# A two-layer gated cross-attention and feed-forward kernel: token loads on two queues, first queries stored per half, second queries among the first score products

**Profile.** The page is one execution under the profiler, slowest core; times in us unless marked ns, Lnnn a source line. Parts: engine busy times, 40 slices in busy tenths (PEclk is TensorE's granted clock), DMA queues, the critical chain, the costliest instruction groups (busy, mean ns, idle before and its releaser), DMA issues.

```text
span 724.8 us, 10165 instructions
## 1 busy us (share of the span) xinstructions
PE 674.2 (93%) x3612; PEld 331.3 (46%) x3628; DVE 549.9 (76%) x1201; ACT 417.2 (58%) x538; POOL 162.7 (22%) x243
## 2 busy tenths in 40 slices
PE   4899999999999999999999999999999999999878
PEld 2433333454555545454454555544443444444345
DVE  2687997877888778886778877878498849996274
ACT  2247766854345733557335564366876677767755
POOL 6115334531001320122201222023230221031032
PEclk9999999999999999999999999999999999999989
DMA  6958688324210241202412134031722060400001
GB/s 233 258 165 297 189 250 268 89 45 132 45 44 31 46 132 44 45 31 76 113 32 52 40 94 107 4 108 55 175 60 61 1 175 16 89 2 17 1 11 49
DMA packets 39026, 66.74 MB, mean 92 GB/s; under 512 B 5184, under 2 KB 13888, under 8 KB 38720
## 3 DMA queue, kind: packets, MB, share of 16 engines
q1 hardware_dynamic: 38128, 65.57, 32.4%
q10 hardware_dynamic: 848, 0.53, 0.3%
HBM read 38.29 MB, written 27.26 MB: 90 GB/s over the span
## 4 chain that ended last, share of the span: by engine, by line
PE 69%; DVE 16%; ACT 9%; issue 4%; DMA 1%; POOL 1%; SPq 0%; DVEq 0%; ACTq 0%
PE psO L859 12%; PE psS L821 11%; PE psX L772 8%; DVE mx L1317 7%; PE psT L845 6%; PE psX L920 5%; PE psX L896 4%; PE psX L921 4%; PE psX L922 4%; PE psX L792 3%; ACT pt L1103 3%; PE psX L975 2%; PE psX L876 2%; PE psX L805 2%; DVE xs L1464 2%
## 5 line engine op out<-in xcount | busy, mean ns | idle before, releaser
L1103 ACT ACTIVATE pt<-psT 128x1024 f32<-128x1024 f32 x250 | 255.7, 1023 | 204.1 <-PE psT L845 201.7
L1317 DVE TENSOR_REDUCE mx<-psS 128x1 f32<-128x512 f32 x512 | 325.6, 680 | 49.0 <-PE psS L821 48.6
L821 PE MATMUL psS<-ks,qs 48*128 48x512 f32 x512 | 141.3, 499 | 1.9 <-DVE mx L1317 1.8
L859 PE MATMUL psO<-pt,vg 128*32 128x512 f32 x1024 | 138.5, 613 | 0.3 <-ACT pt L1103 0.3
L821 PEld LDWEIGHTS psS<-ks,qs 48*128 48x128 f32 x512 | 55.7, 184 | 130.3 <-issue 72.6
L845 PE MATMUL psT<-qs,ks 50*128 50x512 f32 x500 | 110.5, 412 | 3.0 <-ACT pt L1103 2.5
L1464 DVE SCALAR_TENSOR_TENSOR xs<-psX,coef,xs 128x256 f32<-128x256 f32 x128 | 61.8, 483 | 35.6 <-PE psX L922 32.3
L622 POOL TENSOR_TENSOR parts<-qf,parts 128x512 fp32r<-128x512 f32 x30 | 38.4, 1280 | 119.4 <-ACT parts L1047 119.3
L641 POOL TENSOR_SCALAR lnw<-mv 128x4 f32<-128x4 f32 x14 | 3.2, 227 | 259.4 <-DVE mv L1207 259.4
L920 PE MATMUL psX<-moeh,xh 128*128 128x512 f32 x128 | 57.1, 446 | 1.7 <-DVE xs L1464 1.7
L845 PEld LDWEIGHTS psT<-qs,ks 50*128 50x128 f32 x500 | 50.4, 186 | 16.3 <-ACT pt L1103 11.9
(11 more groups left out here) (142 smaller groups left out, 788.0 us busy)
## 6 DMA issues: line engine op xcount, KB each, us to landing
ks<-kd SPq DMA_DIRECT2D x64, 192.0 KB, 4.1
qs<-qd SPq DMA_DIRECT2D x64, 192.0 KB, 4.7
kd<-parts SPq DMA_DIRECT2D x16, 512.0 KB, 2.8
qd<-parts SPq DMA_DIRECT2D x16, 512.0 KB, 2.7
kd<-parts SPq DMA_DIRECT2D x16, 256.0 KB, 3.4
qd<-parts SPq DMA_DIRECT2D x16, 256.0 KB, 3.4
ctxb<-in_ctxT SPq DMA_DIRECT2D x7, 512.0 KB, 4.1
xs<-in_x SPq DMA_DIRECT2D x4, 512.0 KB, 6.3
```

The costliest lines, as they stand in the source:

```text
L821: mm(psS[:, i % 3, :], qs[at:at + KR, 2 * g + a, k * P:(k + 1) * P], ks[at:at + KR, 2 * g + a, :], start=True, stop=True).then_inc(pe_s, 1)
L859: i = mm(psO[32 * j:32 * j + 32, :], vg[:, p % 2, k, g * GH + j, :], pt[:, s % RING, j, :], start=k == 0, stop=k == NT - 1, tile_position= ...
L1103: a(pt[:, G % RING, 2 * half:2 * half + 2, :], t_home(n("T")), ACT.Exp, scale=SCALE).then_inc(a_exp, 1)
L1317: v.tensor_reduce(mx[:, w // GH % 2, r, col:col + 1], psS[:, i % 3, :], AX.X, ALU.max).then_inc(v_max, 1)
```

**Starting point.**

| what | before |
|---|---|
| median of 3 runs | 725.56 us (723.45 to 727.06) |
| profiled execution's own time | 726.6 us |
| its span | 724.8 us |
| PE busy | 674.2 us (93%) |
| DVE busy | 549.9 us (76%) |
| ACT busy | 417.2 us (58%) |
| PE share of the chain that ended last | 69% |
| DMA, mean over the span | 92 GB/s |

**Task.**

```python
q = split_heads(layernorm(x) @ Wq.T + bq)
k = split_heads(ctx @ Wk.T + bk)
v = split_heads(ctx @ Wv.T + bv)
weights = softmax(einsum('bhqd,bhkd->bhqk', q, k) / sqrt(16))
x = x + tanh(g_xattn[l]) * (merge(weights @ v) @ Wo.T + bo)
x = x + tanh(g_ffn[l]) * ffn_l(layernorm(x))
```

**Patch.** Batch 0's tokens are loaded as two halves on the queues of SP and ACT. The head's order is new: products on constants (`EARLY`) run on TensorE ahead of and among the first steps, batch 0's transposes go to a PSUM tile of their own (`psT`) and are copied by VectorE (`HX`), the first queries are projected before the second keys, and each half of these queries (64 rows, one group) is stored and reloaded by itself. ScalarE issues the first reload of keys, the tanh of the gates moves behind the first queries, and the fill of the value tile `vg` is divided between VectorE and GpSimd. The second queries (`SPLIT Q 0 1`), the normalising and the transposes of batch 1 and two loads move from the head to the slots -11 to -9, behind the first score products; the reload of group 3 moves from slot -10 to slot -8.

```diff
-    put(lead, 21, ("RELOAD", (0, 2)))
-    put(lead, 22, ("RELOAD", (0, 3)))
+    put(lead, 21, ("SPLIT", ("Q", 0, 1)), ("LNN", (0, 1, 0, NT)))
+    pair(lead, 23, "XT", step=0)
+    put(lead, 22, ("RELOAD", (0, 2)), *[("LD", (one,)) for one in ("bo", "x2")])
+    put(lead, 24, ("RELOAD", (0, 3)))
...
-    out = [("ST", (0, t)) for t in range(NT)] + [("LNE", (0, 0, NT)), ("LND", (0, 0, NT)), ("SPLIT", ("K", 0, 0)), ("LNV", ())]
-    out += [("SPLIT", ("K", 0, 1))] + [("XT", (c,)) for c in range(NC)]
-    out += [("SPLIT", ("Q", 0, 0)), ("RELOAD", (0, 0)), ("RELOAD", (0, 1))]
-    out += [("ST", (1, t)) for t in range(NT)] + [("LNC", (1, 0, NT)), ("SPLIT", ("Q", 0, 1))]
-    out += [("LD", (one,)) for one in ("bo", "x2")]
-    out += [("VV", (0, 0)), ("VV", (0, 1)), ("LNN", (0, 1, 0, NT))]
-    out += [("WARM", (5,))] + [("XT", (c,)) for c in range(NC)]
+    out = [("ST", (0, t)) for t in range(NT)] + [("LNE", (0, 0, NT)), ("LND", (0, 0, NT)), ("EARLY", (16,))]
+    out += [("SPLIT", ("K", 0, 0)), ("EARLY", (4,)), ("LNV", ()), ("HX", (0,)), ("HX", (1,)), ("EARLY", (4,))]
+    out += [("SPLIT", ("Q", 0, 0)), ("VG", ()), ("TANH", ()), ("RK", (0,)), ("QS", (0,)), ("RQ", (0,))]
+    out += [("SPLIT", ("K", 0, 1)), ("QS", (1,)), ("RK", (1,)), ("RQ", (1,))]
+    out += [("VV", (0, 0)), ("VV", (0, 1))] + [("ST", (1, t)) for t in range(NT)] + [("LNC", (1, 0, NT))]
...
 # SyncE
-                load(xs[:, 0], tokens(x, 0), d_x[0])
+                load(xs[:, 0, 0:2], tokens(x, 0)[:, 0:2], d_x[0])
...
+            def first_store(half):
+                own = slice(half * GH * DH, (half + 1) * GH * DH)
+                if due(v_split, dve_parts(FIRST_Q + 1)):
+                    sp.wait_ge(v_split, dve_parts(FIRST_Q + 1))
+                sp.dma_start(qd[0, 0, own, 0:2, :], parts[own, FIRST_Q % 2, 0:2, :]).then_inc(d_h[half], 16)
+                sp.dma_start(qd[0, 0, own, 2, :], parts[own, FIRST_Q % 2, 0, :]).then_inc(d_h[half], 16)
...
 # GpSimd: identf, identb and ones first, then negm, halfs, ks, iota; vg[:, 1] later
-                g.memset(vg[:], 1.0).then_inc(c_pool, 1)
+            def value_ones():
+                g.memset(vg[:, 1], 1.0).then_inc(c_pool, 1)
...
 # TensorE
+            def first_xt(c):
+                for t in range(NT):
+                    if due(v_xn, t + 1):
+                        pe.wait_ge(v_xn, t + 1)
+                    i = nc.tensor.transpose(psT[:, c, t * P:(t + 1) * P], xn[:, t, c * P:(c + 1) * P], identf[:])
+                i.then_inc(pe_hx, 1)
+            def early(k):
+                if due(c_pool, POOL_EARLY):
+                    pe.wait_ge(c_pool, POOL_EARLY)
+                for i in range(k):
+                    mm(psO[:, 0:2 * P], identb[:], ones[:].bitcast(BF16), start=True, stop=True)
...
 # ScalarE
+                load(xs[:, 0, 2:4], tokens(x, 0)[:, 2:4], d_x[0])
                 load(ctxb[:, 0], weight(ctxT[0]), d_ctx[0])
...
+            def first_keys(g):
...
+                if due(d_p[i % 2], 32 * (stores(i) + 1)):
+                    act.wait_ge(d_p[i % 2], 32 * (stores(i) + 1))
+                pairs = kd[0, 0, 0:GH * DH].rearrange("(a r d) s t -> r (d s) a t", r=2, d=DH)
+                for r in range(2):
+                    load(ks[HALF * r:HALF * r + KR, 0:2, :].bitcast(F32), pairs[r], dk[0])
...
 # VectorE
+            def init():
+                v.memset(vg[:, 0], 1.0).then_inc(v_vg, 1)
+            def first_xt(c):
+                if due(pe_hx, c + 1):
+                    dve.wait_ge(pe_hx, c + 1)
+                v.tensor_copy(xnt[:, c, :], psT[:, c, :]).then_inc(v_hx, 1)
```

More of the change, by code:

```diff
@@ L375, in build @@
         c_tanh = sem("c_tanh")
+        v_vg = sem("v_vg")
+        pe_hx = sem("pe_hx")
+        v_hx = sem("v_hx")
+        d_h = [sem(f"d_h{half}") for half in range(2)]
         d_ctx = [sem(f"d_ctx{r}") for r in range(2)]
@@ L447, in build @@
         HQ_OPS = 4
-        POOL_ID, POOL_KS, POOL_HALFS, POOL_VG, POOL_ALL = 2, 3, 6, 7, 10
+        POOL_ID, POOL_EARLY, POOL_HALFS, POOL_KS, POOL_VG = 2, 5, 7, 8, 10
+        POOL_ALL = 10
         split_no = {}
@@ L453, in build, with stores @@
                 split_no[args] = len(split_no)
+        FIRST_Q = split_no["Q", 0, 0]
+        def stores(i):
+            return i // 2 - (i % 2 == FIRST_Q % 2 and i > FIRST_Q)
         def by_dve(i):
@@ L543, in split @@
                 at, pr = (kd if what == "K" else qd)[p], parts[:, i % 2]
+                if i == FIRST_Q:
+                    return
                 if by_dve(i):
@@ L555, in split, with reload @@
                     sp.dma_start(at[c, :, 2, :], pr[:, 1, :]).then_inc(d_p[i % 2], 16)
-            def reload(p, g):
+            def first_store(half):
[4 more added lines that the diff above has]
+                sp.dma_start(qd[0, 0, own, 2, :], parts[own, FIRST_Q % 2, 0, :]).then_inc(d_h[half], 16)
+            def reload(p, g, kinds="KQ"):
                 c, r0 = g // 2, g % 2 * GH * DH
@@ L563, in reload @@
                 for what, stack, dram, sm in (("K", ks, kd, dk), ("Q", qs, qd, dq)):
+                    if what not in kinds:
+                        continue
                     i = split_no[what, p, c]
-                    if due(d_p[i % 2], 32 * (i // 2 + 1)):
-                        sp.wait_ge(d_p[i % 2], 32 * (i // 2 + 1))
+                    if i == FIRST_Q:
+                        if due(d_h[g], 32):
+                            sp.wait_ge(d_h[g], 32)
+                    elif due(d_p[i % 2], 32 * (stores(i) + 1)):
+                        sp.wait_ge(d_p[i % 2], 32 * (stores(i) + 1))
                     pairs = dram[p, c, r0:r0 + GH * DH].rearrange("(a r d) s t -> r (d s) a t", r=2, d=DH)
@@ L570, in reload, with first_queries @@
                                      ).then_inc(sm[g], 16)
+            def first_keys(g):
+                if g:
+                    reload(0, g, "K")
+            def first_queries(g):
+                reload(0, g, "Q")
             def max_rows(g):
@@ L584, in xout @@
                 sp.dma_start(out[b, t * P:(t + 1) * P, :], xs[:, b, t, :]).then_inc(d_out, 16)
-            walk({"INIT": init, "LD": later, "CTX": ctx_load, "SPLIT": split, "RELOAD": reload, "MT": max_rows,
+            walk({"INIT": init, "RK": first_keys, "QS": first_store, "RQ": first_queries, "LD": later, "CTX": ctx_load, "SPLIT": split, "RELOAD": reload, "MT": max_rows,
                   "XOUT": xout}, n)
@@ L602, in init @@
                                 pattern=[[-1, P]], channel_multiplier=1).then_inc(c_pool, 1)
-                g.memset(ks[:].bitcast(F32), -1.0).then_inc(c_pool, 1)
+                g.memset(identb[:], 0.0).then_inc(c_pool, 1)
+                if due(c_pool, 3):
+                    pool.wait_ge(c_pool, 3)
+                g.affine_select(out=identb[:], in_=identb[:], compare_op=ALU.not_equal, fill=1.0, base=0,
+                                pattern=[[-1, P]], channel_multiplier=1).then_inc(c_pool, 1)
                 g.memset(ones[:], 1.0).then_inc(c_pool, 1)
@@ L606, in init @@
                 g.memset(halfs[:], -0.5).then_inc(c_pool, 1)
-                g.memset(vg[:], 1.0).then_inc(c_pool, 1)
[L608 to L612, removed]
+                g.memset(ks[:].bitcast(F32), -1.0).then_inc(c_pool, 1)
                 g.iota(iota8[:], pattern=[[1, NE]], base=0, channel_multiplier=0,
                        allow_small_or_imprecise_dtypes=True).then_inc(c_pool, 1)
+            def value_ones():
+                g.memset(vg[:, 1], 1.0).then_inc(c_pool, 1)
             def split(what, p, c):
@@ L725, in hquant @@
                 g.tensor_scalar(hh[:, t, :], hh[:, t, :], am[:, 5, t:t + 1], MAGIC, ALU.mult, ALU.add).then_inc(p_hq, 1)
-            walk({"INIT": init, "SPLIT": split, "LNC": ln, "LNP": norm_rows, "LNE": power, "BIAS": bias, "XH": tokens_low, "MH": experts_low,
+            walk({"INIT": init, "VG": value_ones, "SPLIT": split, "LNC": ln, "LNP": norm_rows, "LNE": power, "BIAS": bias, "XH": tokens_low, "MH": experts_low,
                   "XQ": xq, "HQ": hquant}, n)
@@ L771, in split @@
                 for k in range(NC):
+                    if what == "Q":
+                        if due(v_hx, k + 1):
+                            pe.wait_ge(v_hx, k + 1)
                     i = mm(o, w[:, k, c * P:(c + 1) * P], src[:, k, :], start=k == 0, stop=k == NC - 1)
@@ L1005, in keep_busy @@
                     mm(psO[:], identb[:], w1q[:, 0, 0:S], start=True, stop=True)
-            walk({"INIT": init, "WS": weight_sums, "SPLIT": split, "VV": vv, "XT": xt, "S": s_pair, "T": t_pair, "PV": pv_quad,
+            walk({"INIT": init, "EARLY": early, "HX": first_xt, "WS": weight_sums, "SPLIT": split, "VV": vv, "XT": xt, "S": s_pair, "T": t_pair, "PV": pv_quad,
                   "MT": m_transpose, "NT": o_transpose, "OT": ot, "OP": op, "RT": router, "ME": experts, "XB": xb,
@@ L1028, in init, with gates @@
                 load(gate[:, 2:4], rows(g_ffn, 2), c_gates)
+            def gates():
```

(34 more changed lines are left out.)

**After the run.** Run time went up by 0.70%.

| what | after |
|---|---|
| median of 19 runs | 731.07 us (727.72 to 736.40); 19 runs of the kernel before: 725.80 us |
| ratio to before | 1.0070, 95% interval 1.0051 to 1.0088 |
| profiled execution's own time | 729.05 us |
| its span | 727.2 us |
| PE / DVE / ACT busy | 681.1 / 552.8 / 415.9 us |

The change makes the kernel slower by 0.7%, about 5 us. Apart from the products on constants the work hardly differs; the order of the first 48 us does. First the timeline of the changed kernel, in the columns of the earlier trace rows: tokens, first keys, power, first queries' low part, their reload, first scores, then what now stands among the first maxima, the second queries' store, the copy of the maxima and the first `T`.

The account below looks back on a forecast made before the run. TensorE, nearly full from 50 us, was taken as the bound, so only an earlier first `T` could help. The terms 6.5 - 3 - 1 = 2.5 us gave 723.0 us, range 718.5 to 727.5.

Parts of the forecast that it names:

- Only an earlier first `T` can shorten the run: Whole run: TensorE is nearly full from 50 us and unchanged there, so only a first `T` before 43.29 us helps.
- Tokens and layer norm about 1.7 us earlier: Head: two token queues and the fill order bring tokens (6.55 us) and the layer norm's power (9.23) forward about 1.7 us.
- The maxima start 6.5 us earlier: Head: first queries ready at 15 us instead of 19.80; half store and reload let maxima start near 22, not 28.66.
- About 3 us come back in the stage of the maxima: First maxima: second queries cost VectorE 0.75 us of work and about 1.8 us of waiting, batch 1's transposes about 0.5.
- 1 us or more lost at the copy of the maxima: First group's maxima copy: shares the reloads' queue and full DMA engines with later stores, reloads and loads; 1 us or more.
- The strongest way to no gain, 727 us: Copy of the maxima lands behind late reloads, first `T` stays at 43 us or later; 727 us, no separate chance given.

**Why the prediction was wrong.**

In what follows, the first `T` is the first score product with keys as rows; it needs the maxima of the first group of heads, copied by DMA into the stack of queries. The forecast was 2.5 us faster (723.0, range 718.5 to 727.5), as 6.5 us of an earlier start less 3 us in the stage of the maxima and 1 us at their copy; the kernel took 731.07 against 725.80, 5.3 us slower. The sign of the sum was wrong. At the first `T`, the same three terms measured 2.93 - 5.39 - 1.35 = -3.81 us in one execution and 3.92 - 5.37 - 3.49 = -4.94 in another: the gain was less than two thirds of the forecast, and each loss was larger.

The main cause: the second queries' projection was moved from the head in between the first score products. Done alone on the kernel before, this move gave a ratio of 1.0071 (1.0043 to 1.0099), the whole change 1.0070 (1.0051 to 1.0088). It costs in three places. TensorE, with that work, batch 1's transposes and five constant products gone from the head, idles for 4.03 us ahead of the first score product and continues at a granted clock of 0.50; with the second queries alone taken out of the head of the kernel before, TensorE's idle time ahead of the transposes that lead to the scores went from 1.42 to 4.20 us, and with them put back into the head of the changed kernel the 4.03 us became 1.07. The moved work fills the stage of the first maxima. And its store and reloads come later (the last reload at 41.25 us instead of 35.60), so that the copy of the first maxima meets busy DMA engines (share 0.90 from 38 to 43 us instead of 0.77), and TensorE waits for it and in some runs slows a second time.

The kernel before shows that the move is enough for the whole loss. That taking it back restores the time was not shown: with the second queries back in the head of the changed kernel the ratio was still 1.0054 (1.0026 to 1.0082), with another wait in its place.

Step by step:

- *Only an earlier first `T` can shorten the run.* Not contradicted, but not tested: no run had an earlier first `T`. A delay does stay: in one execution the copies of the maxima of the second to seventh groups are all 3.68 or 3.69 us late.
- *Tokens and layer norm about 1.7 us earlier.* Right in direction, with more gain than forecast: 2.34 us for the first statistics (6.55 to 4.21) and 2.44 us for the power (9.23 to 6.79).
- *The maxima start 6.5 us earlier.* Failed in size: 2.93 us (28.66 to 25.73). The queries were ready at 16.20 us, not 15, behind the first keys' four products, which took 3.75 us; in a second execution, where these took 1.95, the queries were ready at 14.99 and the maxima started 3.92 us earlier than before. The step that failed in both is the way from store to first maximum: 9.50 and 9.72 us (16.23 to 25.73, 15.02 to 24.74), not the 7 us that the estimate implied; before it took 8.83. Halving the store did not shorten its way: the reload was issued at 20.98, 3.6 us after the end of the half's issue (17.37), where before it was issued 2.97 us after that of the whole store (20.64 to 23.61). Nor were the 8.83 us the store and the reload alone; the first scores stood behind batch 1's transposes, which waited for ScalarE (a row of the kernel before):

```profile
27.13 1.06 PE L805 MATMUL psX<-identf,xn 128*128 128x128 f32 x8 [1.42 <-ACT xn L1060]
```

- *About 3 us come back in the stage of the maxima.* Undersized: the step was right for a TensorE at full speed, and that condition was not stated. In the changed kernel the stage took 15.92 us instead of 10.53, 5.39 more. With the idle time filled by constant products it took 13.69, 3.16 more: 1.50 us of VectorE's wait against the 1.8 forecast, 0.75 us of its work, 0.82 us behind the transposes. The missing 2.2 us is the low clock. It follows from the step above: by the forecast's own times the wait ahead of the first score would have been about 1 us (an estimate: in the second execution, with queries at 14.99 us, the values' products ended at 20.25, and a maximum at 22 needs its scores at 21.2), and after waits of 0.97 and 1.07 us in two runs the next products ran at full speed. The wait became 4.03 us, in the second execution 3.66. The kernel before shows both speeds in its head (eight products for the first keys took 5.93 us, eight for the queries 3.67), so the lower one could have been a rival with a price.
- *1 us or more lost at the copy of the maxima.* The mechanism was right and the size too small: from the first group's maxima to the first `T` it took 1.35 and 3.49 us longer than before. The wait was 0.97 us in one execution of the changed kernel and 3.10 in another. After waits of 1.62, 2.31, 2.83 and 3.10 us in four executions the clock fell ahead of the next products; after 0.97 and 0.26 it did not. It also fell with no such wait, in the run with the second queries back in the head (0.50 from 43 to 48 us). With the idle time filled, the first wait turned 2.72 us at `T` into 5.24 us at the second group; in the second execution of the changed kernel 4.94 became 7.52.
- *The strongest way to no gain, 727 us:* a first `T` held at 43 us or later, the copy of the maxima landing behind late reloads. The right direction, but `T` came at 47.10 and 48.23 and the low clock was not in it.

The Trainium skill's page "TensorE: Matmul & The Clock Gate", section "Part 1: The HAM clock gate (the "warmup" mystery)", says that TensorE's clock is halved by default and released by sustained activity. The traces agree on the half: 3.78 us against 1.98 us for the same four products.

The Trainium skill's page "DMA: Bandwidth & Descriptors", section "Issuing engines are not separate DMA queues", says that DMAs issued by different engines run on the same 16 DMA engines and interleave. The run with the idle time filled and the maxima's copy on ScalarE's queue agrees: the copy still needed 4.15 us after its issue, at a DMA share of 0.99.

What stays open: no repair brought the time back to before, since each run that kept the clock up ahead of the scores met the DMA wait, or another wait, later. With the second queries back in the head ScalarE waited 7.80 us for the buffer that they share with the first queries, and the ratio was 1.0054; a kernel that gives them a buffer of their own there was not tried. With the idle time filled and the copy on its own queue `T` started only 0.81 us late in the profile and the ratio was still 1.0066, so a single profile doesn't show how often the second drop comes. All runs together tell a little more: the mean granted clock had a median of 0.984 in 19 runs of the changed kernel, 0.985 in ten with the idle time filled and 0.988 in 31 of the kernel before. By an estimate from these, 0.004 of 730 us, about 3 of the 5.3 us go with the clock, if TensorE was needed all the while. How much of the copy's 4.15 us is full engines and how much a small copy's own time in this order was not measured; before, it landed within 2.6 us (issue ended at 40.71, `T` at 43.29 without a wait).

**What to carry to other kernels.**

Work that is taken out of a head to shorten it may have been what kept TensorE running through a DMA wait: add up its idle time in the new order, and price the products behind it at the slower level. Before you move a store and its reload later, look at which small, urgent transfer they will then stand beside. An earlier start gained nothing here; it is worth something only if the last link (here the copy of the maxima) comes earlier too.

**What was not expected of the hardware.**

- From the end of the issue of the maxima's copy to the first `T` that needed it, the same kernel took 3.66 us in one execution (43.44 to 47.10) and 6.06 in another (42.17 to 48.23).
- Sixteen constant products just ahead did not settle the speed of the first keys' four products: in eight executions of kernels with the new head these took 3.72 to 3.75 us three times and 1.95 or 1.96 five times, behind idle times of 0.66 to 1.71 us. (The profile gives a granted clock of 1.00 there in both cases, so only the durations show it.) That, not the DMA, is why the changed kernel's first reload left at 20.98 us in one execution and at 19.79 in another: from the store's issue to the reload it took 4.75 and 4.77 us.
- Behind a wait of 1.62 us the granted clock was 0.50 from 44 to 50 us (four products 3.78 us instead of 1.98), and the delay grew by 2.8 us: 0.81 us at the first `T`, 3.63 at the second group.
